# Projections at chunk ends, weight copies ahead of high parts, and a mixer between FFN blocks

## The diff under test

The two projections of text rows stand after blocks 3 and 7 instead of 5 and 9. For the last block VectorE adds the two parts of `y`, and TensorE does one product where it did two. For the third and fourth chunk the table of turns reads its powers from a copy in PSUM.

In the layers, step 0 has no high part, and only two of the weights' centering groups; step 1 has two groups and their copies. The high parts of the steps are spread anew, and two come after the layers, with two low parts behind them on GpSimd. In even steps the fourth FFN block, and its activation, stand behind the mixer's products; the activation is done behind the next step's first variance. The filler products (`keep_clock`) ahead of steps 4 and 6 are gone. The gate's products of the first tile wait for all weights but the last ones, and its low-rank output waits for those.

```diff
@@ first stage, VectorE
+                if q == 2:
+                    dve.wait_ge(powers_moved, 1)
                 dve.tensor_tensor(turns[:], small[:, RHO, q * H_CHUNK:(q + 1) * H_CHUNK].unsqueeze(2).to_broadcast([P, H_CHUNK, NJ]),
-                                  powers[:].unsqueeze(1).to_broadcast([P, H_CHUNK, NJ]), ALU.mult).then_inc(turns_steps, 1)
+                                  (powers_ps if q > 1 else powers[:]).unsqueeze(1).to_broadcast([P, H_CHUNK, NJ]), ALU.mult).then_inc(turns_steps, 1)
...
+                if n == N_BLOCK - 1:
+                    dve.wait_ge(y1_made, n + 1)
+                    dve.wait_ge(y2_made, n + 1)
+                    dve.tensor_tensor(y[:, r, 0], y[:, r, 0], y[:, r, 1], ALU.add).then_inc(last_y_made, 1)
...
+                    if n == 0:
+                        dve.wait_ge(xT_moved, 2)
+                        dve.tensor_copy(powers_ps, powers[:]).then_inc(powers_moved, 1)
@@ first stage, TensorE
+                if n == N_BLOCK - 1:
+                    pe.wait_ge(last_y_made, 1)
+                parts = 1 if n == N_BLOCK - 1 else 2
...
-                    for part in range(2):
+                    for part in range(parts):
...
-                if n in (5, 9):
-                    project(0 if n == 5 else 1)
+                if n in (3, 7):
+                    project(0 if n == 3 else 1)
@@ layers, the pieces' places (HIGHS: early, opening, between, closing)
-        HIGHS = {0: (0, 0, 3, 0), 1: (1, 1, 1, 1), 2: (1, 0, 1, 0), 3: (1, 1, 1, 1), 4: (1, 0, 1, 0), 5: (1, 1, 1, 1), 6: (1, 0, 1, 0), 7: (1, 0, 1, 1)}
-        POOL_LOWS = {2: (1, 2), 3: (4, 5, 6), 4: (8, 9, 10), 5: (12, 13, 14), 6: (16, 17, 18), 7: (21, 22), 8: (23,)}
-        DVE_LOWS = {1: 0, 2: 3, 3: 7, 4: 11, 5: 15, 6: 19, 7: 20}
+        HIGHS = {0: (0, 0, 0, 0), 1: (0, 0, 1, 2), 2: (1, 1, 1, 0), 3: (1, 0, 1, 1), 4: (1, 1, 1, 0), 5: (1, 0, 1, 1),
+                 6: (1, 1, 2, 0), 7: (1, 0, 1, 1), UNITS: (0, 0, 0, 2)}
+        POOL_LOWS = {2: (1, 2), 3: (4, 5, 7), 4: (8, 10, 11), 5: (13,), 6: (14, 16, 17), 7: (18, 20), UNITS: (21,), UNITS + 1: (22, 23)}
+        DVE_LOWS = {2: (0, 3), 3: (6,), 4: (9,), 5: (12,), 6: (15,), 7: (19,)}
@@ layers, ScalarE
-                        for k in range(between):
-                            next_high()
+                        for k in range(2):
                             move_weights(k)
...
-                        hidden_silu(two)
+                        hidden_silu(two, range(FC - 1))
...
                     variance(1, two)
+                    if i > 1:
+                        hidden_silu(two - 1, [FC - 1])
...
-                        move_weights(2 + i)
+                        for k in (2, 3):
+                            move_weights(k)
...
             level_back(0)
+            highs_of(HIGHS[UNITS][-1])
@@ layers, TensorE
-                if 1 <= i <= 2:
-                    center_weights(2 + i)
+                for k in {1: (2, 3), 2: (4,)}.get(i, ()):
+                    center_weights(k)
                 if first_leads(i):
-                    if i > 2:
-                        keep_clock(3, 6)
...
-                        hidden(two)
+                        hidden(two, range(FC - 1))
...
                 if i == 0:
-                    for k in range(3):
+                    for k in range(2):
                         center_weights(k)
                 center_mix(one)
...
                 if two is not None and first_leads(i):
+                    hidden(two, [FC - 1])
                     back(two)
@@ experts, TensorE
-                    weights_split(N_WF)
+                    weights_split(WF_B)
...
             def low_output(t, n):
+                if t == 0 and n == 0:
+                    weights_split(N_WF)
```

More of the change, by code:

```diff
@@ L257, in tokens_and_projection @@
         second_ps = level_ps[:, 512:1024].rearrange("p (k h) -> p k h", k=4)
+        powers_ps = y_ps[:, 0:NJ]
         k_ps = [k[:].rearrange("p (h e j) -> p h e j", h=H_BLOCK, e=2) for k in k_bank]
@@ L286, in tokens_and_projection @@
         k_moved = sem(ctx, "k_moved")
+        last_y_made = sem(ctx, "last_y_made")
+        powers_moved = sem(ctx, "powers_moved")
         win_counted = sem(ctx, "win_counted")
@@ L756, in expand @@
                     to = k_bank[g % 2][:, (first + h) * BATCH * NA:(first + h + heads) * BATCH * NA]
-                    for part in range(2):
+                    for part in range(parts):
                         mm = pe.matmul(to, y[:, r, part, h:h + 2].rearrange("p h b c -> p (h b c)"),
-                                       x[:, r, h:h + heads].rearrange("p h b a -> p (h b a)"), start=(part == 0), stop=(part == 1))
+                                       x[:, r, h:h + heads].rearrange("p h b a -> p (h b a)"), start=(part == 0), stop=(part == parts - 1))
                 mm.then_inc(k_done, 1)
@@ L1010, in layers_and_experts @@
         PIECES = LOADS * SPLITS
-        HIGHS = {0: (0, 0, 3, 0), 1: (1, 1, 1, 1), 2: (1, 0, 1, 0), 3: (1, 1, 1, 1), 4: (1, 0, 1, 0), 5: (1, 1, 1, 1), 6: (1, 0, 1, 0), 7: (1, 0, 1, 1)}
-        POOL_LOWS = {2: (1, 2), 3: (4, 5, 6), 4: (8, 9, 10), 5: (12, 13, 14), 6: (16, 17, 18), 7: (21, 22), 8: (23,)}
-        DVE_LOWS = {1: 0, 2: 3, 3: 7, 4: 11, 5: 15, 6: 19, 7: 20}
+        HIGHS = {0: (0, 0, 0, 0), 1: (0, 0, 1, 2), 2: (1, 1, 1, 0), 3: (1, 0, 1, 1), 4: (1, 1, 1, 0), 5: (1, 0, 1, 1),
+                 6: (1, 1, 2, 0), 7: (1, 0, 1, 1), UNITS: (0, 0, 0, 2)}
+        POOL_LOWS = {2: (1, 2), 3: (4, 5, 7), 4: (8, 10, 11), 5: (13,), 6: (14, 16, 17), 7: (18, 20), UNITS: (21,), UNITS + 1: (22, 23)}
+        DVE_LOWS = {2: (0, 3), 3: (6,), 4: (9,), 5: (12,), 6: (15,), 7: (19,)}
         assert sum(sum(k) for k in HIGHS.values()) == PIECES
-        assert sorted([n for k in POOL_LOWS.values() for n in k] + list(DVE_LOWS.values())) == list(range(PIECES))
+        assert sorted(n for k in (*POOL_LOWS.values(), *DVE_LOWS.values()) for n in k) == list(range(PIECES))
         def pool_lows(n):
@@ L1023, in dve_lows @@
         def dve_lows(n):
-            return sum(k < n for k in DVE_LOWS.values())
+            return sum(k < n for several in DVE_LOWS.values() for k in several)
         def slots(eng, slot):
@@ L1152, in _ @@
             row_rstd(0, UNITS + 1)
+            for n in POOL_LOWS[UNITS + 1]:
+                split_low(n)
             slots(pool, slot)
@@ L1332, in _ @@
                 if not first_leads(i):
-                    split_low(DVE_LOWS[i])
+                    for n in DVE_LOWS.get(i, ()):
+                        split_low(n)
                 l = one // BATCH
@@ L1351, in _ @@
                     late_tokens()
-                if i > 0 and first_leads(i):
-                    split_low(DVE_LOWS[i])
+                if first_leads(i):
+                    for n in DVE_LOWS.get(i, ()):
+                        split_low(n)
             for n in (ag_added, low_made, low_lo_made):
@@ L1456, in bias_sum @@
             def bias_sum():
-                act.activation(squares[1][:, 0, 0:KC], bin_row[:, DIM:], ACT.Copy, accum_out=bias_mean).then_inc(bias_counted, 1)
+                act.activation(x_hi[:, 0, 0:KC], bin_row[:, DIM:], ACT.Copy, accum_out=bias_mean).then_inc(bias_counted, 1)
             def wout_sum():
@@ L1463, in wout_sum @@
                     act.wait_ge(load_in[n % LOAD_RING], 16 * (n // LOAD_RING + 1))
+                act.wait_ge(bias_counted, 1)
                 act.activation(x_hi[:, 0], raw_out, ACT.Copy, scale=1.0 / VOC, accum_out=wout_mean).then_inc(wout_counted, 1)
```

## The program it belongs to

```python
h = s4d_kernel(log_dt, x, B, inv_A_real, A_imag, 1024)        # (16, 128, 1024): tokens made by an S4D kernel
h = concatenate([h, txt], axis=1)                             # (16, 256, 1024)

z = einsum('blv,dv->bld', layernorm(h), Win) + bin            # DIM = 128
for layer in range(4):
    z = z + sconv(silu(layernorm(z))) * sc_lin                # mixer: a decaying rotation along the sequence
    z = z + W2 @ silu(W1 @ layernorm(z) + b1) + b2            # FFN, 512 wide
h = h + einsum('bld,vd->blv', layernorm(z), Wout) + bout

r = layernorm(h)                                              # 8 experts of rank 16, the top 2 per row
h = h + (r @ base_w.T + base_b + 2.0 * lora_of_top2(r))
```

## The kernel as it stood

| what | value |
|---|---|
| time, median of 3 runs | 213.77 us (213.14 to 224.81) |
| the profiled execution's own time | 213.52 us |
| its span on the slowest core | 211.5 us (cores: 209.1 to 211.5) |
| busy share of TensorE, VectorE, GpSimd, ScalarE | 84%, 66%, 60%, 56% |
| TensorE busy from 20 to 60 us | 35.2 of 40 us |
| TensorE busy from 60 to 140 us | 68.2 of 80 us |
| TensorE's granted clock from 20 to 30 us, from 30 to 40 us, from 40 us on | 0.56, 0.93, 1.00 |

### Profiler output for the unedited kernel

One profiled execution on the slowest core, in us unless ns is written; L12 is line 12 of the kernel. 1 busy time (PEld: TensorE's weight loads), 2 busy tenths in 40 slices (PEclk: granted clock), 3 DMA queues, 4 the chain that ended last, 5 costly groups with the idle time before them and its releaser, 6 DMA issues.

```text
span 211.5 us, 3513 instructions; the slowest of 8 cores (209.1 to 211.5 us)
## 1 busy us (share of the span) xinstructions
PE 176.6 (84%) x1133; PEld 155.2 (73%) x1133; DVE 139.8 (66%) x319; ACT 118.4 (56%) x306; POOL 127.1 (60%) x212
## 2 busy tenths in 40 slices
PE   0025699989995867988898899899999999999994
PEld 0025599888995765866786687698788888888994
DVE  0999999898984843776767768377746724814503
ACT  3999886979854469788678677853340030012000
POOL 3875999999987677797667688262391500410300
PEclk9999559999999999999999999999999999999999
DMA  3798000000000593047462000000002002001102
GB/s 84 153 297 279 3 2 3 0 0 3 0 0 0 141 297 75 6 139 236 137 163 115 0 0 5 0 0 2 3 0 99 0 3 99 0 0 50 53 0 99
DMA packets 4529, 13.46 MB, mean 64 GB/s; under 512 B 928, under 2 KB 1568, under 8 KB 4256
## 3 DMA queue, kind: packets, MB, share of 16 engines
q1 hardware_dynamic: 4512, 13.25, 20.5%
HBM read 11.15 MB, written 2.10 MB: 63 GB/s over the span
## 4 chain that ended last, share of the span: by engine, by line
PE 51%; ACT 5%; DMA 3%; POOL 3%; issue 3%; DVE 1%; POOLq 0%
PE banks L1642 27%; PE banks L1602 6%; PE banks L1614 6%; DMA wf_raw<-in_experts 3%; PE banks L1570 3%; ACT squares L1386 2%; PE banks L1685 2%; POOL l_rstd L1069 2%; PE banks L1669 2%; ACT y2l L1424 1%; PE banks L1580 1%; PE banks L1683 1%; DVE xn L1169 1%; PE banks L1553 1%; POOL wf L1074 1%
## 5 line engine op out<-in xcount | busy, mean ns | idle before, releaser
L1642 PE MATMUL banks<-wf,x_hi 128*128 128x512 f32 (+1 forms) x144 | 36.6, 374 | 0.0
L758 PE MATMUL k_ps<-xs,ys 128*128 128x128 f32 (+1 forms) x256 | 32.5, 289 | 2.1 <-POOL ys L403 1.2
L758 PEld LDWEIGHTS k_ps<-xs,ys 128*128 128x128 f32 x256 | 31.8, 206 | 2.7 <-issue 2.6
L1099 POOL TENSOR_TENSOR row<-row,kT 128x1024 f32<-128x1024 f32 x4 | 9.6, 2392 | 37.7 <-DVE conv_im L1243 37.7
L1642 PEld LDWEIGHTS banks<-wf,x_hi 128*128 128x128 f32 x144 | 24.9, 188 | 4.5
L1069 POOL TENSOR_TENSOR l_rstd<-var,minus_half 128x2 f32<-128x2 f32 x18 | 12.6, 699 | 16.7 <-ACT squares L1386 16.7
L1642 PE MATMUL banks<-wf,x_lo 128*128 128x512 f32 (+1 forms) x72 | 20.9, 369 | 0.0
L1602 PE MATMUL banks<-y2l,w 128*128 128x256 f32 x64 | 16.5, 390 | 2.8 <-ACT y2l L1424 2.5
L1386 ACT ACTIVATE squares<-banks,eps_part 128x128 f32<-128x128 f32 x36 | 12.9, 364 | 8.9 <-PE banks L1614 4.7
L403 POOL TENSOR_TENSOR ys<-w_im,n 128x512 f32<-128x512 f32 x16 | 17.1, 1069 | 0.7
L685 ACT ACTIVATE kT<-k_ps 64x128 f32<-64x128 f32 (+1 forms) x36 | 13.2, 366 | 5.6 <-PE k_ps L758 4.8
(11 more groups left out here) (225 smaller groups left out, 436.4 us busy)
## 6 DMA issues: line engine op xcount, KB each, us to landing
wf_raw<-in_experts SPq DMA_DIRECT2D x6, 708.0 KB, 5.8
out<-row SPq DMA_DIRECT2D x7, 256.0 KB, 2.0
w_raw<-in_experts SPq DMA_DIRECT2D x2, 708.0 KB, 4.8
row<-in_txt SPq DMA_DIRECT2D x2, 512.0 KB, 8.4
w<-in_w_t SPq DMA_DIRECT2D x1, 1024.0 KB, 10.7
w_raw<-in_w_n SPq DMA_DIRECT2D x1, 1024.0 KB, 12.5
kT<-in_row_bias SPq DMA_DIRECT2D x2, 512.0 KB, 8.9
win_sb<-in_win_n SPq DMA_DIRECT2D x1, 512.0 KB, 5.0
```

The lines of the kernel that those rows point to most:

```text
L758: mm = pe.matmul(to, y[:, r, part, h:h + 2].rearrange("p h b c -> p (h b c)"), x[:, r, h:h + heads].rearrange("p h b a -> p (h b a)"), sta ...
L1642: mm = pe.matmul(dst, x, w, start=(start and k == 0), stop=(stop and k == 2))
```

## Forecast, written ahead of the run

TensorE was busy 84% of the span and its expert stage unchanged, so gains lay before about 136 us: 2.0 + 1.2 + 0.7 = 3.9 us, cut to 3.5 us for VectorE and GpSimd, giving 210.3 us, range 208.4 to 213.0.

## Measured

The kernel now needs 0.5% less time.

The changed kernel takes 212.64 us, the kernel before 213.75 us (medians of 20 runs each); the ratio is 0.995, interval 0.993 to 0.997. The profiled execution of the changed kernel has a span of 210.5 us on its slowest core, against 211.5 us. So about 1.1 us was won, where 3.5 us was forecast.

What follows compares the result with a forecast made beforehand.

Steps and rivals of the forecast that it cites:

- The start of the layers: Start of the layer stage: 1.6 us load wait and a 1.16 us centering group go, 0.8 us taken back, net 2.0 us.
- the layers: Odd layer steps: no high part (0.48 us) directly ahead of the scaling the FFN waits for; 1.2 us over three steps.
- the expert stage stays as long as it is: From about 136 us to the end: waits almost only on TensorE, length unchanged, so any gain lies before it.
- the load's wait leaves the chain: Step 0: without a high part the copies no longer wait for the experts' weight load; TensorE idled 1.6 us.
- what it saves there should move the end by the same amount: Before the expert stage: time saved there shortens the whole kernel equally.
- The first stage: TensorE's first stage: projection fills a 0.61 us idle gap, half the last block's products go; 0.7 us expected.
- placed at the chunk's end, it fills that gap: First stage: a 2.0 us projection moved to the chunk's end fills TensorE's 0.61 us idle time.
- in three odd steps I expect 0.4 us each: Layers' odd steps: with no high part ahead of the scaling, 0.4 us saved in each, 1.2 us together.
- The mixer between FFN blocks three and four: Layers: the mixer ahead of the fourth FFN block lets normalized rows come in time; no size of its own.
- the filler products ahead of steps 4 and 6: Layers: fillers end before the next transposes' input, so leaving them out wins nothing.
- The named way to a slower time: VectorE's addition, last FFN block and late low parts add 1 us each, load's wait moves into step 1: 215 us.

## Review

### Why the prediction was wrong

The forecast was 3.9 us in three terms, cut to 3.5 us; 1.1 us was measured (213.75 to 212.64 us, ratio 0.995, interval 0.993 to 0.997). **Two terms failed. The start of the layers gave 0.98 us of 2.0 us on the slowest core, because TensorE lost its clock at the border of the stages; that cost about 1.0 us. And the layers, which were to give 1.2 us, took 0.2 us more, so 1.4 us of the forecast are missing there.**

Right was that the expert stage stays as long as it is (76.0 us before, 76.1 us after, from its second transposes to the end of the span), and that the load's wait leaves the chain.

**The start of the layers, forecast 2.0 us, measured 0.98 us.** The term took the products' durations from the trace of before, at the full clock. The prediction did not ask what a sooner end of TensorE's first stage does while the stage itself ends with another engine. TensorE's idle stretch grew from 1.06 to 2.60 us, the granted clock fell from 1.00 to 0.86 and 0.80 in the next two stretches of 5 us, part of which TensorE therefore ran at 1.2 GHz and not at 2.4 GHz, and the first group of transposes took 1.92 us, not 1.04 us. Six filler products in that stretch, and nothing else, brought the clock back to 1.00 and the time from 212.36 to 211.49 us on one chip (0.9977, interval 0.9955 to 0.9999, and 0.9927, interval 0.9901 to 0.9952, of the kernel before).

The Trainium skill, page "TensorE: Matmul & The Clock Gate", Part 1, says that "the default state is throttled, and activity releases the throttle". These traces agree: with the stretch filled the clock stayed at 1.00 on all cores, and with the stretch left idle it fell on 15 of 16.

With the clock kept the distance from the layers' first product to the first hidden products (the FFN's first products) of step 1 was 12.04 us, against 14.05 us on the slowest core before: the 2.0 us of the forecast. So the mechanism of this term was right, on the core on which it was read. But the step "what it saves there should move the end by the same amount" failed for the kernel, whose time is that of its slowest core. In the profiled execution before, only three of the eight cores waited for the load; the other five took 12.2 us, and ended at 209.1 to 210.1 us, where the slowest ended at 211.5 us. By these spans, an estimate, no more than about 1.5 us of the 2.0 us could reach the kernel's time.

Behind the clock another wait stood. GpSimd works through doublings of rotation tables in step 0, in program order, and the power for step 1's norm comes after them. With the fillers, and one of those doublings moved to step 1, the time fell by another 0.69 us, to 210.80 us, and the distance to 11.44 us. That kernel also leaves out the last doubling of layer 3's table, so it shows that the doubling held that power, and not what a kernel with all doublings would take.

**The first stage, forecast 0.7 us.** Between the slowest cores of the two profiled executions it was 0.28 us, between the medians of their eight cores 0.68 us, and with the clock kept the first-stage part was worth 0.80 us of the kernel's time (211.33 us with it and the fillers, 212.13 us with it undone). So the size came about as forecast, but partly by luck. The step "placed at the chunk's end, it fills that gap" was right, and TensorE saved more than forecast: its last projection of the stage ended 1.82 us sooner. What was missed is that the stage then ends with GpSimd, which lets only a part of that through: VectorE's last operation waited 1.71 us for GpSimd's power, where it had waited 0.26 us. With one doubling taken out of GpSimd's first stage the layers began 1.64 us sooner, which shows who ended it; but the same doubling then stood in the first layer step and held the late row there, and the whole kernel took 211.29 us (ratio 0.9918, interval 0.9891 to 0.9944), the same as with the fillers. And what TensorE saved became the idle stretch that cost the clock: with the whole part undone the changed kernel took 212.13 us and with it 212.36 us, the same within the intervals.

**The layers, forecast 1.2 us, measured -0.2 us.** The step that failed is "in three odd steps I expect 0.4 us each". From the second transposes of step 2 to those of step 4 the kernel before took 15.16 us and the changed one 15.39 us, from there to step 6 15.06 and 15.02 us, from there to the experts 14.87 and 14.86 us. Four readings were missed:

- In step 7 the kernel before had no high part (ScalarE's rounded copy of a piece of weights) ahead of the scaling: its schedule has a 0 at that place, and its scaling began at 127.24 us, right behind the squares. There was nothing to win.
- In steps 3 and 5 the hidden products did come 0.48 us sooner behind ScalarE's squares for the norm (in step 5 0.51 us after them, not 0.99 us). But the mixer's transposes behind them came only 0.25 us sooner (1.28 us after the squares, not 1.53 us): TensorE now waits there for the mixer's rows, which come from the same squares through GpSimd and VectorE. In step 7 of the kernel before, without the high part, it was 1.28 us already, so the trace of before had this limit to read.
- Of the 0.25 us, 0.20 us reached the next step's second transposes in step 3, but only 0.04 us in step 5. There the mixer's way on VectorE took it: VectorE had waited 0.22 us for the mixer's gate from ScalarE; now its own low part (the rest that a piece's rounded copy leaves), at 1.56 us for 1.30 us, holds it 0.34 us past the gate. The Trainium skill, page "GPSIMD Engine Reference", section 1, says that GpSimd shares its SBUF interfaces with VectorE and contends with VectorE's instructions of two SBUF inputs; the low part is one. These traces agree, though no run here takes GpSimd's away: VectorE's low part ended 0.5 us after GpSimd's in both kernels, whether it had begun 0.13 us behind it (1.56 us long) or 0.41 us (1.30 us long), and in step 2 of the kernel before, where it began ahead of GpSimd's, it took 0.64 us.
- The mixer between FFN blocks three and four was counted as a help. In steps 2 and 3 it is a cost: the mixer's input comes late, with the fourth block behind it. With the old order put back those steps took 15.12 us, not 15.39 us, and the layers as a whole were 0.15 us shorter; later steps won 0.10 and 0.05 us by the new order. The kernel's time did not show it: with the fillers and the old order it was 0.9943 of the kernel before (interval 0.9923 to 0.9962), with the fillers alone, on another chip, 0.9921 and 0.9927. The high part newly put ahead of step 2's scaling, moved away, brought the hidden products 0.24 us forward and the steps nothing (15.39 us).

That the filler products ahead of steps 4 and 6 win nothing by going was forecast; the clock is 1.00 in all later stretches of the changed kernel, so they were not needed to keep it there.

The named way to a slower time, that the load's wait only moves into step 1, did not come: in the changed kernel no wait for a load is left on the chain.

### What to carry to other kernels

Before a saving on one engine is counted at the end of a stage, look which engine ends that stage; where it is another one, the saving is idle time, and on TensorE a longer idle stretch can cost more in the next stage than it won. A wait that is taken off the chain is worth its length only up to the next engine that is nearly as late, here GpSimd with work that was in no hurry but stood ahead in its program. A gain in repeated steps has to be read in each of them, past the first operation that moves: one of three steps had nothing to win, and in the other two half of it ended at the next wait. And a wait read on the slowest core is worth to the kernel only the distance to the cores that do not have it.

### What had not been expected of the hardware

TensorE's idle stretch at the border of two stages mostly decided its clock after it, but not always. In eight profiled executions (the kernel before and seven of the variants), on all eight cores of each, the stretch was 0.68 to 1.42 us and the granted clock from 65 to 75 us was 1.00. In two profiled executions of the changed kernel the stretch was 2.59 to 2.75 us, and on 15 of the 16 cores the clock fell: to 0.86 and 0.80 on the slowest core of the first, to 0.67 and 0.65 on that of the second. One core kept 1.00 with a stretch of 2.60 us, the same as on cores that lost the clock, so the length alone does not decide it; what else does is not shown here. From the layers' first product to the first hidden products of step 1 it took 12.04 us on the core that kept the clock, 12.96 to 13.10 us on 14 of the others, and 14.35 us on one. With six filler products in the stretch, 1.5 us in all, the clock stayed on all cores, and the kernel was about 1 us shorter, although the products compute nothing that is used.
